# Layer 0 of quarter q+2 one row tile earlier, three Sinkhorn units carried over a quarter, and another order of ScalarE's squares

### Which function is being tuned?

```python
x_norm = x * rsqrt(mean(x * x) + RMS_EPS)
H_res = sinkhorn_log(x_norm @ W_res.T + H_res_base)      # 50 iterations, tau = 0.1
H_pre, H_post = softmax(...), softmax(...)
x_pre = einsum("btnc,btn->btc", x_streams, H_pre)
x_mixed = einsum("btij,btjc->btic", (1 - g) * I + g * H_res, x_streams)
layer0 = x_mixed + einsum("btc,btn->btnc", x_pre @ W_branch, H_post)
x = x + layer0
...
weights = top_k(h @ gate_w, 2)                           # h = layer 1's linear map of x
shared = relu(h @ up_w) ** 2 @ down_w
routed = (h @ fc1_w @ expert_w * sum(weights)) @ fc2_w
x = x + layernorm(shared + routed) * gamma + beta
```

### What was edited?

It does five things. Layer 0 of quarter q+2 stands behind the first shared product of the second group (before, behind the second), on TensorE and on ScalarE, and ScalarE evicts its logits before the last square. VectorE does the first three Sinkhorn units of q+2 between the last additions of q (for quarter 1, ahead of the loop), so that a quarter begins with unit 3; the units, the absorb and the additions of the first group are regrouped. ScalarE serves the absorb behind the second routed eviction of the first group. The transposes of the next group stand behind the even chunks of the fourth shared product, and the first `up` product waits for the high part only. The squares and the normalisation of tile 3 come two chunks later; GpSimd's two `inverse_rms` come before tile 4.

```diff
@@ constants
+        LAYER0_AT = 1
+        ADV = 3
@@ GpSimd, quarter
-                inverse_deviation(n + 4, 4)
-                finish(n + 4, 4)
                 if prepares:
                     inverse_rms(q + 2, RING + LOOPT * (q + 1), 0)
                     inverse_rms(q + 2, RING + LOOPT * (q + 1), 1)
+                inverse_deviation(n + 4, 4)
+                finish(n + 4, 4)
@@ TensorE
-                        pe.wait_ge(rt_ok, QT * (q - 2) + GT + 3)
+                        pe.wait_ge(rt_ok, QT * (q - 2) + GT + LAYER0_AT + 1)
...
                     if c == 0:
+                        pe.wait_ge(X_hi, QT * q + (g + 1) * GT)
+                    if c == 1:
                         pe.wait_ge(X_ev, QT * q + (g + 1) * GT)
...
-                    if prepares and (g, j) == (1, 2):
+                    if prepares and (g, j) == (1, LAYER0_AT):
                         pe.wait_ge(lg_rd, q + 3)
...
-                        if j == GT - 1 and c % 2:
+                        if j == GT - 1 and c % 2 == 0:
                             if g == 0:
                                 rows(q, 1, c // 2)
...
-                        if prepares and (g, j) == (1, 2):
+                        if prepares and (g, j) == (1, LAYER0_AT):
                             pe.wait_ge(gate_rd, NG * (q + 1) + 1)
                             layer0(q + 2, ring + YT)
@@ ScalarE, layer0
                     copy(h[:, par, t, :], TB[n % 2][:, :]).then_inc(h_ok, 1)
+                    if t == QT - 1:
+                        act.wait_ge(lg_ps, QT * (q + 1))
+                        if not isinstance(q, int) or q:
+                            act.wait_ge(post, POST * (q - 1) + 1)
+                        copy(lgr[:, :, :], lgp).then_inc(lg_rd, 1)
...
-                act.wait_ge(lg_ps, QT * (q + 1))
-                if not isinstance(q, int) or q:
-                    act.wait_ge(post, POST * (q - 1) + 1)
-                copy(lgr[:, :, :], lgp).then_inc(lg_rd, 1)
@@ ScalarE, parts
-                copy(x1T[0][:, :, s], rows)
+                copy(x1T[0][:, :, s], rows).then_inc(X_hi, 1)
@@ ScalarE, quarter
                             normalise(q, 2)
+                        if (g, c) == (1, 3):
                             squares(q, 3)
-                        if (g, c) == (1, 3):
+                        if (g, c) == (1, 5):
                             normalise(q, 3)
...
-                        if prepares and (g, j) == (1, 2):
+                        if prepares and (g, j) == (1, LAYER0_AT):
                             layer0(q + 2, ring + YT, par)
...
+                        if prepares and (g, j) == (1, 1):
+                            sink_logits(q + 2)
+                            sink_kernel(q + 2)
                         if j in (1, 2):
                             squares(q, t - 1)
                             normalise(q, t - 1)
+                        if more and (g, j) == (0, 1):
+                            sink_absorb(q + 1)
                     if g == 0:
-                        if more:
-                            sink_absorb(q + 1)
                         parts_of(q, 1)
                 if more:
                     for j in range(GT):
                         parts(q + 1, 0, j)
-                        if prepares and j == 1:
-                            sink_logits(q + 2)
-                            sink_kernel(q + 2)
@@ VectorE, quarter
-                early(0, GT)
+                early(ADV, GT)
                 routing(q, 0)
-                early(1, GT + 1)
-                early(2, GT + 2)
-                early(3, GT + 3)
-                sinkhorn(4, 1)
+                early(ADV + 1, GT + 1)
+                early(ADV + 2, GT + 2)
+                early(ADV + 3, GT + 3)
                 add_routed(q, 0)
                 if more:
                     softmaxes(q + 1)
-                sinkhorn(5, 1)
-                sinkhorn(6, 1)
+                if more:
+                    units(q + 1, ADV + 4, ABSORB - ADV - 4)
+                    absorb(q + 1)
+                sinkhorn(8, 1)
                 add_routed(q, 1)
-                sinkhorn(7, 1)
-                if more:
-                    absorb(q + 1)
+                sinkhorn(9, 2)
                 add_routed(q, 2)
-                sinkhorn(8, 1)
-                sinkhorn(9, 1)
+                sinkhorn(11, 2)
                 add_routed(q, GT - 1)
-                sinkhorn(10, 2)
                 routing(q, 1)
-                sinkhorn(12, 4)
+                sinkhorn(13, 3)
...
-                add_routed(q, GT + 1)
-                add_routed(q, GT + 2)
                 if prepares:
                     first_logits(q + 2)
                     first_sums(q + 2)
+                    iterations(q + 2, 0, 1)
+                add_routed(q, GT + 1)
+                if prepares:
+                    units(q + 2, 0, 1)
+                    units(q + 2, 1, 1)
+                add_routed(q, GT + 2)
+                if prepares:
+                    units(q + 2, 2, 1)
                 add_routed(q, GT + 3)
-                if prepares:
-                    iterations(q + 2, 0, 1)
...
             iterations(1, 0, 1)
+            units(1, 0, ADV)
```

More of the change, by code:

```diff
@@ L198, in adaln_ffn @@
         low_ok = sem("low_ok")
-        X_ps, X_ev = sem("X_ps"), sem("X_ev")
+        X_ps, X_hi, X_ev = sem("X_ps"), sem("X_hi"), sem("X_ev")
         lo_ok = sem("lo_ok")
```

### What does the profiler show before the change?

The page is one execution under the profiler, slowest core; times in us unless marked ns, Lnnn a source line. Parts: engine busy times, 40 slices in busy tenths (PEclk is TensorE's granted clock), DMA queues, the critical chain, the costliest instruction groups (busy, mean ns, idle before and its releaser), DMA issues. The chain is left out here.

```text
span 849.1 us, 13148 instructions
## 1 busy us (share of the span) xinstructions
PE 732.0 (86%) x2810; PEld 483.3 (57%) x2810; DVE 627.9 (74%) x3109; ACT 286.7 (34%) x571; POOL 378.2 (45%) x466
## 2 busy tenths in 40 slices
PE   5787989217988997999978989999899989999994
PEld 2773457215754765757535747667457646756751
DVE  7899979999999999039999995189999982800000
ACT  2161335213313523544124505352144216225321
POOL 3113346128026932159058702385279139535433
PEclk9997988757999997999989998999999999999998
DMA  7302014000003110001031100020002002000000
GB/s 234 114 16 84 0 48 176 0 0 2 0 2 112 51 38 25 1 13 62 1 101 37 63 0 25 12 62 1 1 14 74 14 25 74 2 12 13 26 12 37
DMA packets 20189, 33.70 MB, mean 40 GB/s; under 512 B 3976, under 2 KB 5128, under 8 KB 20128
## 3 DMA queue, kind: packets, MB, share of 16 engines
q1 hardware_dynamic: 20128, 33.06, 11.8%
HBM read 24.66 MB, written 8.39 MB: 39 GB/s over the span
## 5 line engine op out<-in xcount | busy, mean ns | idle before, releaser
L524 PE MATMUL sb<-dn,rT 128*128 128x512 f32 x512 | 232.2, 600 | 8.4 <-DVE z L1254 8.4
L524 PEld LDWEIGHTS sb<-dn,rT 128*128 128x128 f32 x512 | 96.4, 192 | 110.8 <-issue 97.5
L1148 DVE SCALAR_TENSOR_TENSOR x<-h,coef,x 128x128 f32<-128x128 f32 x448 | 154.8, 397 | 1.0 <-issue 0.8
L359 POOL TENSOR_TENSOR held<-none 128x1 f32<-128x1 f32 x68 | 16.5, 243 | 305.2 <-ACT junk L879 236.9
L1254 DVE SCALAR_TENSOR_TENSOR z<-sb,rts 128x512 f32<-128x512 f32 x32 | 21.9, 686 | 143.7 <-issue 122.3
L1177 DVE TENSOR_REDUCE red<-kt 128x16 f32<-128x64 f32 (+1 forms) x356 | 82.1, 267 | 1.9 <-DVE red L1177 0.4
L524 PE MATMUL ub<-x1T_hi,w_hi 128*128 128x512 f32 x256 | 74.1, 412 | 9.8 <-ACT hT L760 9.7
L437 POOL TENSOR_TENSOR x1T_lo<-hT,x1T_hi 128x512 fp32r<-128x512 f32 x32 | 46.3, 1458 | 74.2 <-ACT hT L760 74.2
L1178 DVE RECIPROCAL uv<-red 128x16 f32<-128x16 f32 (+1 forms) x356 | 72.1, 239 | 2.6 <-DVE red L1177 0.5
L1173 DVE RECIPROCAL uv<-red 128x16 f32<-128x16 f32 (+1 forms) x356 | 71.6, 239 | 0.0
L524 PE MATMUL ub<-x1T_hi,w_lo 128*128 128x512 f32 x256 | 71.0, 400 | 0.0
(11 more groups left out here) (196 smaller groups left out, 1281.0 us busy)
## 6 DMA issues: line engine op xcount, KB each, us to landing
xin<-in_x_dram SPq DMA_DIRECT2D x32, 256.0 KB, 4.4
x<-in_x_dram SPq DMA_DIRECT2D x32, 256.0 KB, 2.7
out_dram<-x SPq DMA_DIRECT2D x32, 256.0 KB, 2.0
dn<-in_L_ffn_up_w_dram SPq DMA_DIRECT2D x1, 2048.0 KB, 10.9
dn<-in_L_ffn_down_w_dram SPq DMA_DIRECT2D x1, 2048.0 KB, 10.4
h<-in_L_cond_weight_dram SPq DMA_DIRECT2D x1, 1024.0 KB, 9.4
z<-in_L_ffn_fc_w_dram SPq DMA_DIRECT2D x2, 512.0 KB, 8.5
rT<-in_L_cond_weights_dram SPq DMA_DIRECT2D x4, 64.0 KB, 4.9
```

The lines of the kernel that those rows point to most:

```text
L524: return nc.tensor.matmul(o, lhsT=l, rhs=r, start=start, stop=stop)
L1148: v.scalar_tensor_tensor(xs, src, c, xs, ALU.mult, ALU.add).then_inc(mix, 1)
```

### How long did it take before?

| | |
|---|---|
| time before, median of 3 | 849.43 us (848.69 to 851.38) |
| the profiled execution: its own time, its span | 850.85 us, 849.1 us |
| TensorE matmul busy | 732.0 us, 86% |
| VectorE busy | 627.9 us, 74% |
| ScalarE busy | 286.7 us, 34% |
| GpSimd busy | 378.2 us, 45% |
| mean granted TensorE clock | 0.929 of full speed |

### What was expected?

The prediction took TensorE as the long engine, standing still only behind VectorE and ScalarE. From 849.4 us it took 31 us of gains and added 12 us of costs: 830 us, range 820 to 843.

### What happened to the run time?

Run time went down by 3.3%.

The changed kernel takes 822.5 us (median; 822.3 to 822.6) against 850.4 us on the same chip, a ratio of 0.967 with a 95% interval of 0.9645 to 0.9695.

What follows compares the result with a forecast made beforehand.

Steps and rivals of the forecast that it cites:

- The direction: Whole kernel: faster with chance 0.87, within 0.3% 0.05, slower 0.08.
- the main term: Ahead of layer 0, twice: TensorE's stop and the cold clock behind it go away, 2 x (5.3 + 3) = 16.6 us.
- The mechanism: At layer 0, one row tile earlier: ScalarE reaches its evictions without VectorE's late addition, for the 16.6 us.
- the cost of the carried units and of ScalarE's absorb behind the second routed eviction: First groups: about 16 us in quarter 0, cancelling in quarter 1, about 3 in quarter 2; put at 12 in all.
- Quarter 0's first group: Gates read about 6 us after TensorE wants them, first addition later, absorb wait; together about 16 us, some given back.
- the return: Three units, 5.5 us each, move into VectorE's idle stretch, shortening its way in quarters 1 and 2; no separate gain given.
- The wait at the absorb: First groups: the fourth routed product waits for one more unit, about 5.5 us behind the addition.
- the strongest way to a slower kernel: Absorb wait costs 10 us in each of three quarters, quarter 0 loses 16: 46 against 31, 864 us; slower 0.08.
- The starts: First products of a group: earlier transposes and waiting for x1T_hi alone take nearly all of 8.5 us in seven starts.
- The squares and the normalisation of tile 3 two chunks later: Before the gates' transposes: squares two chunks later take away 4.2 us of waits and some cold clock, say 6 us.

### Why was the prediction right, and which of its terms were off?

**The direction and the main term were right.** The prediction put 16.6 us on the stop ahead of layer 0, where TensorE waited for ScalarE once in each of two quarters, 5.3 us each, and about 3 us each were lost at the lower clock behind it. With the units put back as before, the early layer 0 alone shortens its two groups from 102.3 and 100.5 us to 92.7 and 92.6 us, 17.6 us. This stop is the main cause of the measured outcome: without the new place of layer 0 and without the carried units the kernel takes 843.9 us, with the new place alone 824.1, with the carried units alone 835.1, and with both 822.5 us.

**The mechanism was half the story.** The prediction said that, with layer 0 one row tile earlier, ScalarE reaches it without VectorE's addition. That holds for the new place (with the carried units alone put back, ScalarE waits 7.0 us for TensorE there). But the carried units (three of VectorE's Sinkhorn units done a quarter ahead) also bring VectorE's addition nearer: 46.6 us behind the start of the second group instead of 50.8 before, and at the old place of layer 0 this alone takes the stop away (groups of 92.7 us). The two parts remove the same stop, so their gains, 19.8 and 8.8 us each alone, make 21.4 us together. Counted by the profiled executions from the start of quarter 0 on, which leaves the stretch ahead of it out, they are 17.5 and 10.1 us alone and 18.3 together.

**The step that failed is the cost of the carried units and of ScalarE's absorb behind the second routed eviction, put at 12 us.** Layer 0 being early, these two take 1.6 us off the time (824.1 to 822.5 us), inside the spread of the former (822.2 to 827.1), and 0.8 us from the start of quarter 0 on. Quarter 0's first group does get 8.8 us longer. The prediction put 16 there: the gates are read 13.3 us later, but the first products wait only 3.3 us for them (it said about 6), and one unit less stands ahead of the first addition. What the prediction named but didn't price is the return, from work moved into VectorE's idle stretch: by spans 3.5, 1.5, 3.9 and 0.6 us in the first groups of quarters 1 and 2, in quarter 2's second group, and in quarter 3, 9.5 us in all.

**The wait at the absorb came as described and near the 5.5 us described**, 5.7, 6.6 and 4.6 us ahead of the fourth routed product, but it doesn't add to the time before in quarters 1 and 2, where TensorE used to stop for VectorE at nearly the same place: these groups changed by -2.1 and +0.2 us. So the strongest way to a slower kernel, 10 us for the absorb in each of three quarters and 16 more in quarter 0, did not come. It is real all the same: with the absorb served one eviction later the kernel takes 812.1 us, 10.4 us less.

**The starts were sized too high, 8.5 us for a measured 3.7.** These are the transposes one product earlier and the first product's wait for the high part of x alone; with both put back the kernel took 826.3 us. All waits of 1.2 us went, as said, but the time came only in part. In the second groups of quarters 0 and 1 the earlier TensorE meets a longer wait at the gates' transposes (0.91 for 0.47 us, read in quarter 0) and gains nothing; in the first groups VectorE's chain is the likely limit, which no run shows apart. **The squares and the normalisation of tile 3 two chunks later, put at 6 us, measured 5.6** (828.1 us with them put back, 826.6 to 831.0). By spans 4.3 us of it lie behind the start of quarter 0, and of the 4.2 us of waits at the gates' transposes, which the prediction took as gone, 2.8 stayed. Undoing parts one by one doesn't add up to the whole here, as the parts overlap.

**The rest of the distance from 830 to 822.5 us** is in good part a stretch that the prediction left out: the profiled execution is 4.7 us ahead when quarter 0 starts, 3.4 of them in a stretch around 110 us where TensorE's clock was low in the one execution and high in the other (40 products there take 4.55 + 6.12 us before, 3.63 + 3.68 after). Much of it can be chance between executions: the kernel with layer 0 alone put back has the same code as the changed one ahead of quarter 0, and yet its quarter 0 starts at 197.6 us, that of the changed one at 193.2. Whether the change has a part in it is open.

### What carries over to other kernels?

Two parts of a change can remove one and the same stop; read for each which wait it takes away, and price the stop once. Work carried from an engine's full stretch into its idle one costs at the first use, where nothing precedes it, and pays in each later round: price both. A request served in order on a third engine (here ScalarE's absorb ahead of an eviction) makes every later item in that queue wait for the requester; here it paid to put it behind the item that the longest engine needs next, 10.4 us.

### What did the runs show of the hardware?

The clock of TensorE can be low with no wait of the engine ahead of it in the records. The view of busy time by stretch, of the kernel before (us, busy of TensorE, weight loads, VectorE, ScalarE and GpSimd, granted clock, DMA share, GB/s):

```profile
105.00:109.00 4.00, 4.00 (x11) 1.71 (x10) 4.00 (x30) 1.68 (x3) 1.27 (x1) 1.00 0.00 0
...
109.00:120.00 11.00, 11.00 (x43) 7.32 (x42) 10.65 (x76) 2.42 (x6) 1.52 (x2) 0.69 0.01 1
```

and of the changed kernel:

```profile
109.00:120.00 11.00, 9.82 (x42) 5.65 (x42) 10.40 (x73) 4.77 (x11) 4.20 (x5) 1.00 0.03 7
```

Both kernels run the same preparation of weights there, and TensorE was busy for 24.0 of the 24 us ahead of it in both. The mean of 0.69 lies between the two levels: part of the stretch ran at 1.2 GHz (the granted clock was 0.50 from 113 to 117 us), part at 2.4 GHz. In the kernel before it begins among 32 products of 8 columns, and eight products of 512 columns behind them take 6.12 us, in the changed kernel 3.68 us. Eight profiles fall in line: quarter 0 starts at 197.9 and 197.6 us where the stretch has 0.69 (the kernel before, and the one with layer 0 put back), at 194.3 and 194.2 us where it has 0.84 (units put back, squares put back), and at 193.2 to 193.9 us in the other four, which have 1.00. The times of one kernel fit this, though only one execution of each was looked at by stretch: with both parts put back four runs took 840.5 to 841.2 us and six 843.9 to 845.0 us, and the kernel before took 846.7 to 848.5 us six times and 850.7 to 852.3 us seven times. In the former kernel the mean granted clock was 0.934 to 0.936 in the four short runs and 0.927 to 0.932 in the six long ones. So 3 to 4 us of the difference between two single profiles can come from here. The Trainium skill (TensorE: Matmul & The Clock Gate, Part 1: The HAM clock gate) says that the throttled clock is the default and that activity releases it. The lines behind the stops at layer 0 agree (eight products take 2.08 us behind the stop, and 1.05 us some 8 us later), while the stretch at 109 us has no stop ahead of it.
